# Decoder of six windowed-attention layers on eight cores: another order and other moments of issue for the weight loads and the value shifts

**Profile.** One profiled execution on the slowest core, in us unless ns is written; L12 is line 12 of the kernel. 1 busy time (PEld: TensorE's weight loads), 2 busy tenths in 40 slices (PEclk: granted clock), 3 DMA queues, 4 the chain that ended last, 5 costly groups with the idle time before them and its releaser, 6 DMA issues.

```text
span 379.1 us, 13821 instructions; the slowest of 8 cores (374.3 to 379.1 us)
## 1 busy us (share of the span) xinstructions
PE 357.3 (94%) x5403; PEld 261.6 (69%) x5403; DVE 316.8 (84%) x945; ACT 249.4 (66%) x496; POOL 224.3 (59%) x213
## 2 busy tenths in 40 slices
PE   7999997999899997999999999989999999999994
PEld 3757644688665787666786766886666887568893
DVE  3469899997699986799985999967999878999854
ACT  3546654768556967467786578776578684687851
POOL 4358658972178862278852589830788724788410
PEclk9999999999999999899999999999999999999999
DMA  7920001017221027121126300162210262111200
GB/s 153 274 104 2 3 0 44 4 59 195 86 59 45 14 80 209 39 58 46 45 74 194 88 19 27 59 196 63 82 45 3 72 210 62 54 44 56 63 9 14
DMA packets 14550, 27.98 MB, mean 74 GB/s; under 512 B 1995, under 2 KB 3096, under 8 KB 14232
## 3 DMA queue, kind: packets, MB, share of 16 engines
q1 hardware_dynamic: 14400, 27.08, 24.9%
q10 hardware_dynamic: 88, 0.04, 0.1%
HBM read 18.26 MB, written 0.20 MB: 49 GB/s over the span
## 4 chain that ended last, share of the span: by engine, by line
PE 65%; DVE 20%; DMA 6%; issue 5%; ACT 2%; SPq 0%; POOL 0%; DVEq 0%; ACTq 0%
PE banks L1107 18%; PE banks L1124 8%; PE banks L1188 8%; PE banks L1202 7%; PE banks L1156 7%; DMA w_qkv<-in_weights 4%; DVE qk_s L1659 4%; PE banks L1229 4%; DVE qk_c L1647 4%; PE banks L1167 4%; DVE ssq L1668 3%; PE banks L1144 2%; DMA front_packed<-in_front_weights 2%; DVE f_h L1777 2%; PE banks L1258 2%
## 5 line engine op out<-in xcount | busy, mean ns | idle before, releaser
L1574 POOL TENSOR_TENSOR qk_c<-qk_c,qk_s 128x512 f32<-128x512 f32 x72 | 90.6, 1274 | 57.9 <-DVE qk_s L1659 57.9
L1107 PE MATMUL banks<-w_qkv,x_shift 128*128 128x512 f32 x216 | 105.5, 611 | 4.8 <-DMA w_qkv<-in_weights 3.5
L1583 POOL TENSOR_TENSOR qk_c<-qk_c,nrm 128x512 f32<-128x512 f32 x72 | 74.0, 1044 | 30.4 <-DVE nrm L171 29.5
L1107 PEld LDWEIGHTS banks<-w_qkv,x_shift 128*128 128x128 f32 x216 | 36.7, 193 | 35.7 <-issue 27.3
L1668 DVE TENSOR_REDUCE ssq<-sq 128x8 f32<-128x512 f32 x72 | 45.6, 675 | 14.3 <-ACT sq L1410 14.3
L1410 ACT ACTIVATE sq<-banks 128x512 f32<-128x512 f32 x72 | 40.6, 594 | 23.9 <-PE banks L1107 23.9
L1588 POOL TENSOR_TENSOR prob<-prob,pinv 128x512 f32<-128x512 f32 x36 | 37.3, 1043 | 30.4 <-DVE pinv L1718 30.1
L1647 DVE TENSOR_TENSOR qk_c<-banks,rot 128x512 f32<-128x512 f32 x72 | 48.5, 680 | 0.5 <-ACT sq L1410 0.5
L1659 DVE TENSOR_TENSOR qk_s<-banks,rot 128x512 f32<-128x512 f32 x72 | 48.3, 676 | 0.0
L1124 PE MATMUL banks<-const,qk_c 128*128 128x128 f32 x288 | 43.0, 278 | 1.0 <-DVE qk_s L1659 0.7
L1124 PEld LDWEIGHTS banks<-const,qk_c 128*128 128x128 f32 x288 | 32.5, 142 | 13.4 <-issue 5.8
(11 more groups left out here) (165 smaller groups left out, 648.4 us busy)
## 6 DMA issues: line engine op xcount, KB each, us to landing
w_qkv<-in_weights SPq DMA_DIRECT2D x30, 256.0 KB, 4.2
v_back<-v_own SPq DMA_DIRECT2D x36, 192.0 KB, 2.8
weights<-in_weights SPq DMA_DIRECT2D x10, 262.5 KB, 2.9
weights<-in_weights SPq DMA_DIRECT2D x10, 262.0 KB, 2.7
w_qkv<-in_weights SPq DMA_DIRECT2D x1, 1536.0 KB, 15.0
v_back<-v_own SPq DMA_DIRECT2D x24, 64.0 KB, 2.2
weights<-in_weights SPq DMA_DIRECT2D x1, 1049.0 KB, 16.1
front_packed<-in_front_weights SPq DMA_DIRECT2D x1, 487.0 KB, 8.2
```

Of the source, the lines that this page charges most:

```text
L1107: pe.matmul(bank[b][:, :], x_shift[:, tok], w_qkv[:, t // WTILES % 2, cols], start=True, stop=True).then_inc(projected[kind][h], 1)
L1574: pool.tensor_tensor(x, x, qk_s[:, kind, cols], ALU.add).then_inc(rotated[kind][h], 1)
L1583: pool.tensor_tensor(x, x, bcast(nrm[:, t % 2, h, HH * kind:HH * kind + HH], 2, DH), ALU.mult).then_inc(normed[kind][h], 1)
```

**Starting point.**

| | us |
|---|---|
| median of 3 runs | 380.87 (380.71 to 380.98) |
| the profiled execution, its own time | 381.07 |
| its span, slowest core (core 3) | 379.1 |
| spans of the 8 cores | 374.3 to 379.1 |
| TensorE matmul busy in that span | 357.3 (94%) |
| VectorE busy | 316.8 (84%) |
| ScalarE busy | 249.4 (66%) |
| GpSimd busy | 224.3 (59%) |

**Reference program.**

```python
def attn_layer(x, Wqkv, qs, ksc, Wo):          # INNER = 1024, 16 heads of 64
    q, k, v = split(x @ Wqkv)                  # Wqkv: 128 x 3072
    q = l2norm(q) * qs;  k = l2norm(k) * ksc
    q, k = rotary(q), rotary(k)                # scaled cos/sin
    out = local_attention(q, k, v)             # windows of 32; each looks at itself and the one before
    return out @ Wo                            # Wo: 1024 x 128
def ffn_layer(x, g, bln, W1, b1, W2, b2):
    xn = layernorm(x) * g + bln
    a, gate = split(xn @ W1 + b1)
    return a * gelu(gate) @ W2 + b2
for i in range(6):
    x = attn_layer(shift_tokens(x), ...) + x
    x = ffn_layer(shift_tokens(x), ...) + x
```

**Change tried.** The projection weights of layer 1 are loaded at the start, behind those of layer 0. In layer `n` the projection weights of layer `n + 2` are loaded, once all projections of layer `n` are made, in six parts that wait for steps around the start of layer `n + 1`. The other weights of layer `n + 1` are still loaded in layer `n`, in four parts that wait for other steps and stand ahead of the projection parts. The value shifts of a layer are issued in the order of `SHIFT_ORDER` (tile, half) instead of tile by tile.

```diff
--- before.py
+++ after.py
@@ -255,6 +255,7 @@
 
 
 QKV_PARTS, REST_PARTS = 6, 4
+SHIFT_ORDER = ((0, 1), (1, 1), (0, 0), (2, 1), (1, 0), (2, 0))
 QKV_STEP = 3 * INNER // QKV_PARTS
 REST_CUTS = [(W_COLS - 3 * INNER) * n // REST_PARTS for n in range(REST_PARTS + 1)]
 
@@ -403,6 +404,7 @@
         load_projections(sp, a, k, 0)
         sp.dma_start(only[:, 0:small.start], a["front_consts"][:, 0:small.start]).then_inc(s_window, 16)
         load_weights(sp, a, k, 0)
+        load_projections(sp, a, k, 1)
 
     def pool_program(pool):
         def spread_keys(e):
@@ -1009,10 +1011,14 @@
         lo = W_AT[name] - 3 * INNER
         return weights[:, n, lo:lo + dict(W_PARTS)[name]]
 
-    def weights_in(t, parts):
+    def projections_in(t):
+
+        return 16 * (1 + QKV_PARTS * (t // WTILES // 2))
+
+    def weights_in(t):
 
         layer = t // WTILES
-        return 16 * (parts * ((layer + 1) // 2) if layer % 2 else 1 + parts * (layer // 2))
+        return 16 * (REST_PARTS * ((layer + 1) // 2) if layer % 2 else 1 + REST_PARTS * (layer // 2))
 
     def need_back(eng, t, h):
 
@@ -1036,29 +1042,31 @@
                 sp.dma_start(v_back[0:WIN, j, cols], v_own[P - WIN:P, j - 1, cols]).then_inc(back_in[j][h], 16)
             sp.dma_start(v_back[WIN:P, j, cols], v_own[0:P - WIN, j, cols]).then_inc(back_in[j][h], 16)
 
-        def load_next(layer):
+        def load_ahead(layer):
 
             t = WTILES * layer
+            need(sp, f_added, t)
+            steps = ((att_made[1], t + 2), (out_made[1], t + 2), (probT_made[1], t + 3), (att_made[0], t + 3))
+            for part, (made, value) in enumerate(steps):
+                sp.wait_ge(made, value)
+                load_weights_part(sp, a, k, layer + 1, part)
+            if layer + 2 == DEPTH:
+                return
             for kind in range(3):
                 for h in range(2):
-                    need(sp, projected[kind][h], t)
-            need(sp, f_added, t)
-            paced = ((att_made[0], t + 1), (att_made[1], t + 1), (kT_made[1], t + 3), (att_made[0], t + 2),
-                     (att_made[1], t + 2), (probT_made[0], t + 3))
-            for part, (made, value) in enumerate(paced):
+                    sp.wait_ge(projected[kind][h], t + WTILES)
+            steps = ((projected[1][0], t + 4), (projected[0][1], t + 4), (att_made[1], t + 3), (out_made[0], t + 3),
+                     (f_added, t + 2), (projected[0][0], t + 5))
+            for part, (made, value) in enumerate(steps):
                 sp.wait_ge(made, value)
-                load_projection_part(sp, a, k, layer + 1, part)
-            paced = ((att_made[0], t + 3), (att_made[1], t + 3), (out_made[1], t + 3), (f_added, t + 2))
-            for part, (made, value) in enumerate(paced):
-                sp.wait_ge(made, value)
-                load_weights_part(sp, a, k, layer + 1, part)
+                load_projection_part(sp, a, k, layer + 2, part)
 
         sp.wait_ge(zeroed, ZEROED)
-        for t in range(TILES):
-            for h in range(2):
-                shift_values(t, h)
-            if t % WTILES == WTILES - 1 and t < TILES - 1:
-                load_next(t // WTILES)
+        for layer in range(DEPTH):
+            for j, h in SHIFT_ORDER:
+                shift_values(WTILES * layer + j, h)
+            if layer < DEPTH - 1:
+                load_ahead(layer)
         for j in range(WTILES):
             sp.wait_ge(skip_added, j + 1)
             sp.dma_start(out[P * j:P * j + P, :], stream[:, j, :]).then_inc(stored, 16)
@@ -1101,7 +1109,7 @@
                 pe.wait_ge(x_ready, t + 1)
             bank_turn(b, *((turned[kind][h] if kind < 2 else values_ready[h]), t + 1))
             if t % WTILES == 0:
-                pe.wait_ge(k["s_qkv_in"][t // WTILES % 2], weights_in(t, QKV_PARTS))
+                pe.wait_ge(k["s_qkv_in"][t // WTILES % 2], projections_in(t))
 
             tok, cols = slice(P * (t % WTILES), P * (t % WTILES) + P), weight_columns(h, kind)
             pe.matmul(bank[b][:, :], x_shift[:, tok], w_qkv[:, t // WTILES % 2, cols],
@@ -1197,7 +1205,7 @@
             if h == 0:
                 bank_turn(OUT_BANK, att_added, t + 1)
                 if t % WTILES == 0:
-                    pe.wait_ge(k["s_rest_in"][t // WTILES % 2], weights_in(t, REST_PARTS))
+                    pe.wait_ge(k["s_rest_in"][t // WTILES % 2], weights_in(t))
             for c in range(HP * h, HP * h + HP):
                 last = pe.matmul(bank[OUT_BANK][:, 0:D], attT[:, c, :], W(t, "wo")[:, D * c:D * c + D],
                                  start=(c == 0), stop=(c == PAIRS - 1))
```

**After the run.** Faster: a run takes 1.5% less time than it did.

The changed kernel takes 375.48 us (median, 375.01 to 376.87) beside 380.93 us for the kernel before (380.71 to 383.3). The ratio is 0.9849, 95% interval 0.9801 to 0.9897: 5.45 us, 1.5%, faster. Executions in which cores of a die ran at a lower clock for much of the time are left out of all times and ratios in this document; means over cores also take in those cores of such executions that kept full clock.

The account below looks back on a forecast made before the run. TensorE was taken to bound the kernel where the change acts. 380.87 less 3.5 us of weight waits and 1.6 us of clock gave 375.8, taken as 376.2 us for possible VectorE waits and lower-sitting other cores; range 374.2 to 379.6 us.

Parts of the forecast that it names:

- TensorE bounds the layer: Inner layers: TensorE is busy 53 to 54 of 56 us; the idle time it can shed sits at the layer boundary.
- All the waits for these weights go: First projection at the layer boundary: four waits for late-issued projection weights vanish when loaded a layer ahead, 3.5 us.
- The projections behind the longest wait return to full clock: Layer 2's eight projections, after a 1.55 us wait, take 5.28 us at clock 0.76; full clock gains 1.6 us.
- "issue" waits: TensorE idle pieces of 0.6 and 1.0 us that may go or move; nothing counted for them.
- Some of it comes back as waits for VectorE: Some of the gain may return as waits for VectorE; one reason to take 376.2 us instead of 375.8.
- other cores show less low clock and sit lower: Cores other than the one read have less low clock and sit lower already; another reason for 376.2 us.
- The way to end slower: Boundary: value shifts queue behind the 1.5 MB, 5 us new waits plus 1.6 us clock, 382.4 us; slower by over 0.2%: 0.08.
- set the order of the value shifts aside: Value shifts at the boundary: nobody on TensorE waits for them before the change; no gain counted for their new order.

Follow-up runs that it names:

- both small edits: The kernel before with the new order of the value shifts and the last projection part waiting for the same step as the fifth: 377.35 us, ratio 0.992.

**Why the prediction was right, and which step it missed.**

**TensorE bounds the layer, so an idle time taken from it at the layer boundary comes off the total: right.** In the profiled executions the mean core waited 3.4 us for projection weights before and 0 after, and its span fell by 4.1 us, from 376.9 to 372.8. With the projection loads left out altogether the kernel took 375.4 us on one chip, with the change 375.48 on another: nearly the whole cost of the loads was the wait.

**All the waits for these weights go, 3.5 us on the slowest core: right.** On that core, core 3, none is left; on the slowest core of the changed kernel TensorE starts the eight projections of layer 2 at 147.93 us instead of 151.26.

**The projections behind the longest wait return to full clock, 1.6 us: right for the core that was read.** The granted clock of that stretch was 0.76 before, and the windows of the changed kernel's slowest core show 1.00 at both boundaries read; the eight projections take 3.70 us instead of 5.28. Span 379.1 less 372.8 of that core is 6.3 us, and 3.5 of weights, 1.6 of clock and 0.9 of "issue" waits (1.8 before, 0.9 after) make 6.0. That this core had such a stretch is chance: over the profiles of this case the clock fell behind four of eleven waits of 1.3 us or more. The Trainium skill, "TensorE: Matmul & The Clock Gate", section "HAM oscillation — how this bites in real kernels", tells of the same pattern: a wait for a DMA lets the clock fall, and the matmuls after it pay. The trace agrees in kind: one projection took 1193 ns behind the wait of 1.55 us and 592 ns elsewhere, that is 1.2 instead of 2.4 GHz.

**Some of it comes back as waits for VectorE: wrong.** The wait for VectorE's sum ahead of the transposes is 1.9 us in five pieces before and after. The forecast set 376.2 us and not its sum, 375.8, for this and because other cores show less low clock and sit lower. That second reason was misread in part: core 7 stood at 0.994, below core 3's 0.995, and spanned 378.6 us. The measured 375.48 us is nearer the sum, but its four executions spread from 375.01 to 376.87 us and cannot tell the two apart.

**"Issue" waits, in which TensorE waits for nothing that the profile shows, may go or move: they moved.** They were 0.85 us on the mean core before and 1.1 after; the piece of 1.0 us ahead of the output projection at 252 us on core 3 is gone, and one of 1.2 us stands inside attention on core 2.

**The way to end slower (value shifts late behind the new loads, and the clock down with them) did not happen:** no core waits for shifted values.

**The step that missed is the cause of the lateness.** The forecast gave the whole gain to loading a layer ahead, and set the order of the value shifts aside because TensorE does not wait for shifts. SyncE does. It issues in program order, and the shift of the last tile's first half, whose values come last, stood ahead of the second half's shift and of the loads; so the 1.5 MB started 7.7 us before TensorE was ready for them and took 9.2 us to land (slowest core, layer 2). With nothing but the new order of the shifts, and the weights still loaded within the layer, the kernel took 376.61 us: nothing stands between the last shift and the loads, they start 9.2 us ahead, and the mean core waits 0.5 us in all instead of 3.4. With nothing but the loads a layer ahead and the old order, it took 376.49 us and waited for no weights. Both took out the same wait, so either would have done for most of the gain, and the number came out right although its reason named only one of two edits that suffice. Letting only the last of the load's six parts go earlier, together with the fifth, changed nothing: ratio 1.0012, 0.9986 to 1.0037. The Trainium skill, "DMA: Bandwidth & Descriptors", section "Rules for kernel authors", has the rule in general: issue the DMA early, compute, and wait late. The trace agrees, and the runs add what "early" meant here: with a lead of 7.7 us TensorE waited 1.55 us, with 9.2 us it waited 0.57 us.

**What the main cause is, then:** TensorE reached 35 of the 40 layer boundaries of the eight cores before the projection weights had landed, by up to 1.6 us, because SyncE's in-order queue started their load too late; 3.4 us a core in total. That the change beats either half alone by about 1 us (375.48 beside 376.61 and 376.49) is not settled: they were timed on another chip, where the kernel before had a median of 379.51 us in four executions, so that each half gained 2.9 and 3.0 us there beside 5.45 us for the whole change on its chip; and of the mean spans (372.7 beside 373.2 and 373.2) only half a microsecond is left. The new steps for the rest of the weights were not tried alone; the kernel without projection loads keeps the old steps and still takes the same time as the changed one, which leaves the new ones no visible part.

**What to carry to other kernels.**

When an engine waits for a load, look first at what stood in front of the load in the queue that issues it, not only at the load's own condition: a small transfer that waits for its data holds every later one. Where it cannot go behind the load, put whatever is ready earlier in front of it, so that the load follows it at once: here reordering six small shifts was worth as much, within what the runs can tell, as loading a layer ahead. A load's lead must cover the whole burst with all cores loading at once, measured from its first issue, and an earlier last piece does not help if the burst already fills the time. When two edits remove the same wait, test each alone before the gain is put down to either.

**What the runs showed of the hardware.**

- 1.5 MB in six parts of 256 KB, with all eight cores loading at about the same time, took 7.6 to 10.2 us from the first issue until TensorE could start, with a median of 9.1 us (173 GB/s), over the 84 loads that TensorE waited for in the profiles of the four kernels that load within the layer. How fast SyncE issues the six parts did not show: with the order of the shifts changed it took 6.0 to 6.9 us over them and the median was 9.6 us, with the last part earlier as well it took 2.7 to 3.3 us and the median was 9.5 us. In the kernel before a single part took 4.2 us (median) from issue to landing, and 2.9 us in the changed kernel, which spreads the six over 10 us. The Trainium skill, "DMA: Bandwidth & Descriptors", section "Measured (HBM→SBUF, 128 partitions, SWDGE, issued from GpSimd)", has 6.15 us for 1 MB with a core alone and says that both cores of a pair streaming share the rate; an estimate from that page, with a core alone, is 9.2 us for 1.5 MB at its time per byte. These loads come out near it, although eight cores load and SyncE issues them.
- The clock after a wait: in five profiles (the kernel before, the last part's step alone on two chips, the order alone, both) TensorE waited 84 times for `w_qkv` on 38 cores. The granted clock fell to half behind four of the eleven waits of 1.3 us or more (1.35, 1.55, 1.61 and 2.20 us; the eight projections then took 5.28 to 5.37 us instead of 3.67) and behind none of the 73 shorter ones; waits of 1.62, 1.64 and 1.74 us left it at full. Such a wait is thus a risk and no certainty, and the metric takes the slowest of eight cores: on one chip 23 of 112 core executions of the kernel before had a mean clock under 0.996 (mean span 378.1 us, against 375.8 at 0.998 and over), and 1 of 40 of the kernel with both small edits. Part of that difference in span is the longer wait itself, and not every low mean clock comes from these waits: in two of the profiled cores the stretch stood at 10 to 16 us, ahead of all layers.
